# An attention, expert and LoRA kernel: products over 128 rows, maxima turned in f32, and another order around two waits

## The diff under test

Every product of the first attention now spans 128 rows of the array. The units read QA and KA over all 128 rows. KB has two copies, one for each half of the heads, with the other 64 rows zeroed by GpSimd at the start. Z and the selector `sel` have 128 rows: the maxima lie on rows 0 to 15 and 32 to 47, the 77 keys on 64 to 127 and 16 more places below, the rest are zeroed through rows of the selector that hold zeros. The mask, the padding and the selector are loaded in several transfers for it, after GpSimd has filled a part with ones.

The maxima are transposed in f32. ScalarE copies them into Z as bf16, and VectorE subtracts to make the low part. `pair_scores` is split into `pair_keys` and `pair_mask`, and in batch 0 the first two chunks' key products and the queries of batch 1 stand around the transposes of the maxima. Three of four value transposes move from the units of batch 0 into its chunks. The normalizations before queries (batches 1 to 3) and before the experts (batches 0 to 2) move from VectorE to ScalarE. The addition of the flags moves from GpSimd into VectorE's context products. In the expert tiles the transposes of the hidden tile stand between gate and up, and the orders on ScalarE and VectorE follow.

```diff
@@ layout
+LO = 32
+KEY_ROWS = ((P // 2, 0, P // 2), (LO + H, P // 2, SK - P // 2))
+SHIFT_ROWS = ((0, 96, H), (LO, 96 + H, H))
+ZERO_ROWS = ((H, SK, LO - H), (LO + H + SK - P // 2, SK + LO - H, 96 - SK - LO + H))
+X_AT, NORM_AT = {(0, 7): 2, (1, 2): 3}, {(0, 5): 2, (0, 9): 3}
-        kq_lo = sb("kq_lo", [P, 2 * HW], F32R)
+        kq_lo = sb("kq_lo", [P, 4 * HW], F32R)
-        KB = kq_lo[:, 0:2 * HW].rearrange("p (b h k) -> p b h k", b=2, k=SK)
+        KB = kq_lo[:, :].rearrange("p (b u h k) -> p b u h k", b=2, u=2, k=SK)
@@ loads
-            sp_eng.dma_start(maskt, mask_t).then_inc(mask_in, 16)
-            sp_eng.dma_start(padi[:, :], pad_t).then_inc(mask_in, 16)
-            sp_eng.dma_start(sel[:, :], select).then_inc(sel_in, 16)
+            sp_eng.wait_ge(ones_done, 2)
+            for to, at, m in KEY_ROWS:
+                sp_eng.dma_start(maskt[to:to + m], mask_t[at:at + m]).then_inc(mask_in, 16)
+                sp_eng.dma_start(padi[to:to + m, :], pad_t[at:at + m]).then_inc(mask_in, 16)
+            for to, at, m in (*KEY_ROWS, *SHIFT_ROWS, *ZERO_ROWS):
+                sp_eng.dma_start(sel[to:to + m, :], select[at:at + m]).then_inc(sel_in, 16)
@@ GpSimd
+            for n in range(2):
+                rows_ = slice(P // 2 * (1 - n), P // 2 * (2 - n))
+                pool.wait_ge((ones_done, kb_zero)[n], 2 - n)
+                pool.memset(KB[rows_, :, n, :, :].bitcast(F32), 0.0).then_inc(kb_zero, 1)
-                pool.tensor_tensor(KB[:, b % 2, :, :], spread(keys_lo[:, b, 0:SK].bitcast(F32), 1, HALF),
-                                   spread(own, 2, SK), ALU.mult).then_inc(kb_done, 1)
+                for n in range(2):
+                    rows_ = slice(P // 2 * n, P // 2 * (n + 1))
+                    pool.tensor_tensor(KB[rows_, b % 2, n, :, :], spread(keys_lo[rows_, b, 0:SK].bitcast(F32), 1, HALF),
+                                       spread(own[rows_, :], 2, SK), ALU.mult).then_inc(kb_done, 1)
+                    pool.wait_ge(kb_done, 2 * b + n + 1)
-                for t in range(b * TB, (b + 1) * TB):
-                    ins = pool.tensor_scalar(X[:, t, :], X[:, t, :], flags[:, t:t + 1], None, ALU.add)
@@ ScalarE
-                act.activation(Z[96:96 + 2 * H, b, :], T1[0:2 * H, 0:S // 2].bitcast(BF16), ACT.Copy).then_inc(t1_freed, 1)
+                act.activation(Z[0:H, b, :], T1[0:H, :], ACT.Copy).then_inc(shift_high, 1)
+            def norm_early(n, slot):
+                b = n % B
+                act.wait_ge(offset_early, n)
+                for t in range(TB):
+                    ins = act.activation(XN[:, slot, t, :], X[:, b * TB + t, :], ACT.Identity,
+                                         bias=offset[:, n, t:t + 1], scale=rstd[:, n, t:t + 1])
+                ins.then_inc(ln_done, 1)
             def step(i, k):
+                if k < ST:
+                    silu(i, k)
                 if 1 <= k <= ST:
                     ht_copy(i, k - 1)
-                if k < ST:
-                    silu(i, k)
@@ VectorE
-                then(dve.tensor_copy(shift[:, :, 0:H], negmax[:, :, :]))
-                dve.tensor_tensor(shift[:, :, H:2 * H], negmax[:, :, :], shift[:, :, 0:H], ALU.subtract).then_inc(shift_done, 1)
+            def shift_low(b):
+                dve.wait_ge(shift_high, b + 1)
+                dve.tensor_tensor(Z[LO:LO + H, b, :], T1[0:H, :], Z[0:H, b, :], ALU.subtract).then_inc(t1_freed, 1)
@@ TensorE
-                keys = KA[rows_, b % 2, half, h0 % HALF:h0 % HALF + GH, :].rearrange("p h k -> p (h k)")
-                pe.matmul(o, QA[rows_, b % 2, half, t * P:(t + 1) * P], keys, start=True, stop=False)
-                pe.matmul(o, Z[0:96, b, t * P:(t + 1) * P], sel[0:96, h0 * SK:(h0 + GH) * SK], start=False, stop=True)\
+                keys = KA[:, b % 2, half, h0 % HALF:h0 % HALF + GH, :].rearrange("p h k -> p (h k)")
+                pe.matmul(o, QA[:, b % 2, half, t * P:(t + 1) * P], keys, start=True, stop=False)
+                pe.matmul(o, Z[:, b, t * P:(t + 1) * P], sel[:, h0 * SK:(h0 + GH) * SK], start=False, stop=True)\
                     .then_inc(a_filled, 1)
             def turn_shift(b):
-                pe.wait_ge(shift_done, b + 1)
+                pe.wait_ge(a_freed, a_job("max", b, UNITS - 1) + 1)
                 for t in range(TB):
-                    ins = pe.transpose(T1[0:2 * H, t * P // 2:(t + 1) * P // 2].bitcast(BF16), shift[:, t, :], ident_bf[:, :])
+                    ins = pe.transpose(T1[0:H, t * P:(t + 1) * P], negmax[:, t, :], ident)
-            def pair_scores(b, c):
+            def pair_keys(b, c):
...
-                second = KB[rows_, u, :, :].rearrange("p h k -> p (h k)")[:, at:at + m]
+                second = KB[:, u, half, :, :].rearrange("p h k -> p (h k)")[:, at:at + m]
                 pe.matmul(o, first, QA[:, u, half, :], start=True, stop=False, skip_group_check=True)
-                pe.matmul(o, second, QA[rows_, u, half, :], start=False, stop=False, skip_group_check=True)
-                pe.matmul(o, sel[:, pair_at(c):pair_at(c) + m], Z[:, b, :], start=False, stop=True,
+                pe.matmul(o, second, QA[:, u, half, :], start=False, stop=False, skip_group_check=True)
+            def pair_mask(b, c):
+                n, m = NC * b + c, rows_of(c)
+                if c == 0:
+                    pe.wait_ge(t1_freed, t1("shift", b) + 1)
+                pe.matmul(ringB[n % 2][0:m, :], sel[:, pair_at(c):pair_at(c) + m], Z[:, b, :], start=False, stop=True,
                           skip_group_check=True).then_inc(b_filled, 1)
...
+            pair_keys(0, 0)
+            pair_keys(0, 1)
             turn_shift(0)
+            queries(1)
             for b in range(B):
                 for c in range(NC):
-                    pair_scores(b, c)
-                    if c == 0 and b + 1 < B:
+                    if (b, c) not in ((0, 0), (0, 1)):
+                        pair_keys(b, c)
+                    pair_mask(b, c)
+                    if c == 0 and 1 <= b < B - 1:
                         queries(b + 1)
...
+                    if b == 0 and c in (1, 3, 5):
+                        turn_values((c + 1) // 2)
...
             def step(i, k, e):
+                if k < ST:
+                    half_up(i, k, e[k], 0)
                 if 1 <= k <= ST:
                     turn_hidden(i, k - 1)
                 if k < ST:
-                    gate_up(i, k, e[k])
+                    half_up(i, k, e[k], 1)
```

More of the change, by code:

```diff
@@ L69, in pair_at @@
     return c // NH * HW + c % NH * CH
-T0_USES = [("x", 0), ("x", 1), ("x", 2), ("o", 0), ("x", 3), ("y", 0)] + [(k, b) for b in (1, 2, 3) for k in ("o", "y")]
-T1_USES = ([("flags", 0), ("shift", 0), ("shift", 1), ("wo", 0), ("shift", 2), ("logits", 0), ("wo", 1), ("shift", 3)]
+T0_USES = ([("x", 0), ("x", 1), ("v", 1), ("x", 2), ("x", 3), ("o", 0), ("y", 0)]
+           + [(k, b) for b in (1, 2, 3) for k in ("o", "y")])
+T1_USES = ([("flags", 0), ("shift", 0), ("v", 1), ("v", 2), ("v", 3), ("shift", 1), ("wo", 0), ("shift", 2), ("logits", 0), ("wo", 1), ("shift", 3)]
            + [("logits", 1), ("wo", 2), ("logits", 2), ("wo", 3), ("logits", 3)])
@@ L162, in xattn_moe_xattn_lora_kernel @@
         power = sb("power", [P, TB])
-        offset = sb("offset", [P, 2 * B, TB])
+        offset = sb("offset", [P, 4 * B, TB])
         negmax = sb("negmax", [P, TB, H])
-        shift = sb("shift", [P, TB, 2 * H], BF16)
         O = sb("O", [P, TB, D])
@@ L235, in xattn_moe_xattn_lora_kernel, with value_piece @@
         KA = kq_hi[:, :].rearrange("p (b u h k) -> p b u h k", b=2, u=2, k=SK)
-        KB = kq_lo[:, 0:2 * HW].rearrange("p (b h k) -> p b h k", b=2, k=SK)
+        KB = kq_lo[:, :].rearrange("p (b u h k) -> p b u h k", b=2, u=2, k=SK)
         own = pl[:, HM:HM + HALF]
         ident_bf = tab[:, IDB:IDB + P]
+        def value_piece(b, c):
+            if c < NH - 1:
+                return (accs[0] if b == 0 else T1)[0:CH, c * D:(c + 1) * D]
+            return ringB[0][0:CH, 0:D] if b == 0 else T0[0:CH, (b - 1) * D:b * D]
         def half_tiles(n):
@@ L270, in xattn_moe_xattn_lora_kernel @@
         values_filled, values3_done, experts_done = sem("values_filled"), sem("values3_done"), sem("experts_done")
-        keys_filled, keys_hi_done, keys_lo_done, ka_done, kb_done = (
-            sem(n) for n in ("keys_filled", "keys_hi_done", "keys_lo_done", "ka_done", "kb_done"))
+        keys_filled, keys_hi_done, keys_lo_done, ka_done, kb_done, kb_zero = (
+            sem(n) for n in ("keys_filled", "keys_hi_done", "keys_lo_done", "ka_done", "kb_done", "kb_zero"))
         t0_filled, t0_copied, x_lo_done = sem("t0_filled"), sem("t0_copied"), sem("x_lo_done")
@@ L276, in xattn_moe_xattn_lora_kernel @@
         b_filled, exp_done, pv_done = sem("b_filled"), sem("exp_done"), sem("pv_done")
[L277 to L279 removed]
+        v_filled, v_done, o_first, o_done = (sem(n) for n in ("v_filled", "v_done", "o_first", "o_done"))
```

(82 more changed lines are left out.)

106 lines of the change are left out of this document (49 added, 57 removed).

## What the kernel has to compute

```python
# stage 1: attention over 77 context rows, 16 heads of 8 numbers
scores = einsum('bhqd,bhkd->bhqk', qh, kh) / sqrt(8)
scores = where((padding_mask != 0) & (attn_mask != 0), scores, -inf)
x = x + softmax(scores) @ vh @ Wo.T + bo            # q from layernorm(x)
# stage 2: 8 experts, the best 2 of each row, on layernorm(x)
h = silu(xf @ w_gate) * (xf @ w_up);  out += weight * (h @ w_down)
# stages 3 and 4: attention over the same context with one head, then a LoRA layer
```

## Where the time went without the edit

| What | us |
|---|---|
| median of 3 runs (lowest, highest) | 455.69 (454.98, 456.08) |
| span of the profiled execution | 455.0 |
| TensorE busy (PE) | 388.9 (85%) |
| VectorE busy (DVE) | 190.9 (42%) |
| ScalarE busy (ACT) | 140.7 (31%) |
| GpSimd busy (POOL) | 168.4 (37%) |

### One profiled run, no edit

The page is one execution under the profiler, slowest core; times in us unless marked ns, Lnnn a source line. Parts: engine busy times, 40 slices in busy tenths (PEclk is TensorE's granted clock), DMA queues, the critical chain, the costliest instruction groups (busy, mean ns, idle before and its releaser), DMA issues.

```text
span 455.0 us, 5672 instructions
## 1 busy us (share of the span) xinstructions
PE 388.9 (85%) x1791; PEld 286.3 (63%) x1792; DVE 190.9 (42%) x624; ACT 140.7 (31%) x285; POOL 168.4 (37%) x186
## 2 busy tenths in 40 slices
PE   2797999999999999999971779999999998059665
PEld 2454556766667675677761358888888887038664
DVE  4862434132431313211447724343343343495764
ACT  4202311321123111223310235444444444057512
POOL 3710129220611105102311746666666653360720
PEclk9755755575555555556955599999999999666668
DMA  8600002110230000200000011111111120600002
GB/s 226 222 1 1 0 0 84 56 46 0 76 89 0 1 0 0 69 1 0 24 23 1 1 40 42 41 46 40 40 46 40 40 42 29 190 3 0 0 25 69
DMA packets 20932, 18.85 MB, mean 41 GB/s; under 512 B 2179, under 2 KB 17283, under 8 KB 20912
## 3 DMA queue, kind: packets, MB, share of 16 engines
q1 hardware_dynamic: 18416, 13.48, 10.0%
q0 software_dynamic: 2496, 5.12, 4.2%
HBM read 13.94 MB, written 4.65 MB: 41 GB/s over the span
## 4 chain that ended last, share of the span: by engine, by line
PE 78%; DVE 7%; issue 5%; DMA 4%; POOL 3%; ACT 2%; SPq 1%; DVEq 0%; ACTq 0%; POOLq 0%
PE ps_acc L1270 12%; PE ps_T L1481 8%; PE ps_A L1230 7%; PE ps_B L1257 6%; PE ps_acc L1490 5%; PE ps_B L1258 5%; PE ps_A L1231 5%; PE ps_B L1256 5%; PE ps_A L1170 3%; PE ps_A L1171 3%; PE ps_A L1172 3%; PE ps_B L1170 2%; PE ps_B L1172 2%; PE ps_B L1171 2%; PE ps_T L1547 2%
## 5 line engine op out<-in xcount | busy, mean ns | idle before, releaser
L1270 PEld LDWEIGHTS ps_acc<-sb_vblk,sb_probs 124*128 124x128 f32 (+1 forms) x320 | 63.8, 291 | 1.3 <-issue 0.6
L801 DVE TENSOR_REDUCE sb_negmax<-ps_A 128x4 f32<-128x308 f32 x64 | 31.0, 500 | 78.8 <-PE ps_A L1231 78.5
L567 ACT ACTIVATE sb_probs<-ps_B 124x512 f32<-124x512 f32 (+1 forms) x40 | 23.9, 597 | 129.9 <-PE ps_B L1258 129.9
L1270 PE MATMUL ps_acc<-sb_vblk,sb_probs 124*128 124x27 f32 (+1 forms) x320 | 61.2, 345 | 0.0
L1058 DVE TENSOR_TENSOR sb_work<-sb_work,ps_B 128x512 f32<-128x512 f32 x39 | 26.8, 687 | 72.2 <-PE ps_B L1172 54.7
L471 POOL DMA_INDIRECT expert_rows<-sb_work,sb_didx x39 | 38.4, 984 | 38.0 <-DVE sb_work L1065 38.0
L464 POOL DMA_INDIRECT sb_work<-normed_rows,sb_gidx x39 | 38.1, 976 | 15.7 <-issue 11.3
L385 POOL TENSOR_SCALAR sb_rstd<-sb_mv 128x4 f32<-128x4 f32 x15 | 3.6, 239 | 104.7 <-DVE sb_mv L733 104.3
L1481 PE MATMUL ps_T<-sb_down_w,sb_TF 128*128 x312 | 41.4, 276 | 0.6 <-DVE sb_work L1065 0.6
L1481 PEld LDWEIGHTS ps_T<-sb_down_w,sb_TF 128*128 128x128 f32 x312 | 37.9, 191 | 4.5 <-issue 1.0
L1230 PE MATMUL ps_A<-sb_kq_hi,sb_QA 64*128 64x308 f32 x64 | 37.4, 584 | 1.9 <-DVE sb_negmax L801 1.6
(11 more groups left out here) (261 smaller groups left out, 666.9 us busy)
## 6 DMA issues: line engine op xcount, KB each, us to landing
sb_work<-in_w_gate SPq DMA_DIRECT2D x8, 256.0 KB, 5.9
sb_work<-in_w_up SPq DMA_DIRECT2D x8, 256.0 KB, 2.9
sb_down_w<-in_w_down SPq DMA_DIRECT2D x8, 256.0 KB, 3.6
sb_work<-expert_rows SPq DMA_DIRECT2D x8, 256.0 KB, 4.8
sb_X<-in_x SPq DMA_DIRECT2D x4, 256.0 KB, 6.1
normed_rows<-sb_XN SPq DMA_DIRECT2D x4, 256.0 KB, 2.5
out<-sb_X SPq DMA_DIRECT2D x4, 256.0 KB, 2.3
sb_work<-normed_rows,sb_gidx POOLq DMA_INDIRECT x39, 2.5
```

What stands on the lines that cost most here:

```text
L801: dve.tensor_reduce(negmax[:, t, h0:h0 + GH], ringA[job % 2][:, 0:GH * SK].rearrange("p (h k) -> p h k", k=SK), AX_X, ALU.max, negate=True ...
L1270: ins = pe.matmul(accs[t // 2][:, a:a + 3 * OC], probs[0:m, n % 3, t * P:(t + 1) * P], vblk[0:m, b, c, :], start=(c == 0 and t % 2 == 0), ...
```

## Forecast, written ahead of the run

The prediction took TensorE alone, at a granted clock of 1.2 GHz, to bound the first attention. Its terms summed as 455.7 - 65 + 5 + 1 - 1 - 2, about 394 us, with a range of 370 to 432.

## On the chip

The kernel now needs 20.2% less time.

| Kernel | us, median | ratio to before (95% interval) |
|---|---|---|
| before | 455.88 (454.98 to 458.55, 4 runs) | |
| changed | 363.89 (359.49 to 364.73, 4 runs) | 0.7979 (0.7909 to 0.8049) |

A forecast was written before the change was run, and what follows sets the result against it.

The forecast's parts named there:

- The main cause: First attention: products filling half the array's rows hold the clock at 1.2 GHz; with 128 rows it holds 2.4 GHz.
- The evidence it started from: Kernel before: clock 0.99 from 90 to 96 us at 128-row queries, 0.50 with narrow units, 1.00 in the unitless last batch.
- A product costs nothing more for its extra rows, so what changes is the clock.: First attention: widening to 128 rows leaves a product's cost alone and acts through the clock, giving back some 65 us.
- The factor 0.6: First attention: a batch takes about 0.6 of its time once the clock holds 2.4 GHz.
- The stretch of 164 us: First attention, from about 48 to 212 us: the part said to speed up, giving back some 65 us.
- New waits: First attention: waits for the maxima and short returns to clock 0.50 cost perhaps 5 us.
- The filled shift wait: A wait for the shift, now filled with other work, returns about 1 us.
- the start's zeroing and transfers: Start of the kernel: the extra zeroing and transfers cost 1 us.
- The expert order: Expert tiles: the new order gives about 2 us in all.
- The 0.75 us in 30: Expert tiles: TensorE is busy for 29.25 of 30 us at clock 1.00, so the new order gives at most this.

## Looking back

### Why the prediction was right in its cause and wrong in its size

**The main cause.** The attention ran at 1.2 GHz with TensorE fully busy, because many of its products used 64 or 96 rows of the array. Widening these products alone, with no other edit, took the kernel from 455.3 to 370.8 us, and putting only the key products of the changed kernel back on 64 rows took it to 458.9 us, its clock to 0.54 in the window from 130 to 170 us. The prediction named the rows as the cause, and that was right. How much of the clock's rise comes from the rows themselves, and how much from the weight loads that no longer stand in the open (below), was not separated. Alone, and from 0.50, a block of 64-row products without gaps stayed at 0.50 and one of 128-row products rose, so rows count for something.

**The evidence it started from.** Part of it was misread. The prediction took the window at 0.99, from 90 to 96 us, for the queries' products, and the fall at 96 us for the return of the narrow units. In the trace of the kernel before the last of the queries' products starts at 89.3 us, and the units are back at 91.5:

```profile
89.29 0.39 PE L1172 MATMUL ps_A<-sb_T_hi,sb_first_w 128*128 128x512 f32 x1
...
91.52 0.41 PE L1230 MATMUL ps_A<-sb_kq_hi,sb_QA 64*128 64x308 f32 x1
```

So the clock rose behind the queries' products, which ran from 87.0 us on, and narrow products then ran at full clock for over 4 us before it fell. It also read that the units hold the clock down, since the last batch, which has none, reached 1.00. With only the units widened the kernel took 405.4 us and its last batch ran at 0.50. The pair scores' second product over 64 rows matters too: with that one widened alone the kernel took 399.1 and 429.8 us. The cause was right, but these rows did not prove it.

**"A product costs nothing more for its extra rows, so what changes is the clock."** This is the step that failed. The prediction took 65 us from it; the stretch with the exponentials gave 83 and the start 9. Wide products cost nothing more (0.43 us at 0.50 with 64 rows as with 128, each behind its like), but it missed that a narrow product between wide ones costs more than a wide one. At the same 0.50 clock a unit takes 0.92 us when narrow and 0.54 when wide, and the three products of a pair chunk 1.92 and 1.44, because a weight load of another width is not hidden behind the product that runs. The 48 units and 40 chunks of the 184 us in which the exponentials run come to 48 x 0.38 + 40 x 0.48, an estimate of 37 us if all of it were at 0.50. So somewhat under half of the 83 us that this stretch gave is this, and the rest is the clock. No run separates the two fully, since each raises the other.

**The factor 0.6.** The prediction let a batch take 0.6 of its time. That lay between the weighing product's listed duration (378 ns against 263, 0.70), which overlaps its neighbours, and the 0.42 of the fastest window. In the chain of waits eight weighing products take 1.54 us at 0.50 and 0.81 at 1.00, a factor of 0.53, and the three chunk products fall from 1.92 to 0.76 us, 0.40, by both effects. The stretch as a whole took 101.1 us in place of 184.0, a factor of 0.55, waits included.

**The stretch of 164 us.** The factor was applied to the time from 48 to 212 us. That was cut too short. It left out the units of batch 0, which lie before it: the first exponential started at 33.3 us and not at 42.2, 8.9 us gained. The exponentials span 184 us and not 164. With the measured factor the forecast stretch would have given 164 x 0.45, 74 us, and the full one gives 83.

**New waits.** About 5 us were allowed for VectorE's maxima and for returns to 0.50. This was too little. In the stretch of the exponentials TensorE was never idle before (184.0 us of 184.0). Now it is idle for 5.9 us, as this row shows (length of the stretch, TensorE's busy time, and near the end the clock, 0.97):

```profile
33.30:134.40 101.10, 95.24 (x635) 78.88 (x633) 50.40 (x147) 49.49 (x87) 41.54 (x38) 0.97 0.17 50
```

It waits 2.2 us for queries, 1.7 for maxima and 1.9 for the normalized rows and their low parts. From 37 to 44 us the clock is back at 0.50, an estimate of 3.4 us more (half of 6.8). The factor of 0.55 holds both.

**The start.** The filled shift wait was forecast to return 1 us, and the moved values and normalizations nothing. The first exponential comes 3.6 us earlier than in the kernel with only the rows widened: before it TensorE is idle for 10.3 us and not 15.4, at a mean clock of 1.00 and not 0.83. How much of this is the shift wait was not tried, nor was the 1 us for the start's zeroing and transfers measured by itself. The changed kernel is 6.1 us shorter in its profiled execution than that one, although it loses 3.2 us in the experts. The exponentials' stretch is 5.8 us shorter at nearly the same idle time (5.9 and 5.6 us), because the kernel with only the rows widened returned to 0.50 from 65 to 82 us. Which of the moves keeps the clock up was not tried.

**The expert order.** It was forecast to give 2 us and costs 3. (The 0.75 us in 30 that TensorE was idle are 2.9 us over the 115.5 us of the tiles, so 2 was an estimate within them.) With the old order in the changed kernel, the stretch of the expert tiles took 115.9 us and not 118.6. The transposes between gate and up split them, so that twice in a tile a gate or up product follows short products, and there the next one starts 0.32 us later and not 0.23. The forecast counted TensorE's idle time and not what an order costs in busy time. The total does not settle it (360.1 against 363.9 us, with overlapping intervals), but the stretches split cleanly by the order in nine traces: 115.2 to 116.0 us in five, 118.3 to 118.9 in four.

**Busy share and few rows.** In the kernel before the clock was 0.50 from 240 to 250 us, where TensorE was busy for 1.5 us of 10, but also from 130 to 170 us, where it was busy for all 40. The Trainium skill, TensorE: Matmul & The Clock Gate, section What's actually happening, says that the clock follows how busy TensorE has been. The first window agrees, the second does not. Products over 64 rows, one behind the other, took 0.23 us each at 1.00, as did those over 128, and where the widths alternate both took 0.42. The Trainium skill, same page, section Why this matters for your kernels, says that a product over 32 rows takes the time of one over 128. The runs, with 64 rows, agree for one width in a row and disagree where widths alternate.

### What to carry to other kernels

Read the granted clock beside the busy share. Where TensorE is full and the clock is 0.50, look for products that use part of the rows, and let them span all rows, with zeros or operands that are there anyway: the pace per product of 64 and of 128 rows was the same (0.43 us at 0.50), and the clock could rise. A product whose width differs from its neighbour's also loses its hidden weight load, which shows as a weight load that starts together with its product. List what ran in a window before naming it as the cause of the clock there. Take a speed-up from starts in the chain of waits, not from listed durations of overlapping products, and over the whole stretch that the cause touches.

### What was not expected of the hardware

- Full rows with few columns did not raise the clock: 64 products of 128 rows and 160 columns, 13 us without an idle gap in the view, stayed at 0.50 (one execution). Their weight loads alone fill the 13 us.
- Raising and holding differ, in one execution each. From 0.50, 48 dense products of 64 rows stayed there for 20 us. Once the clock was 1.00, 64 such products held it for 14 us, and 48 that alternate for 20 us. But in the kernel before, it fell from 0.99 to 0.50 at 96 us under the mix of narrow and weighing products.
- The changed kernel's second product multiplies 64 rows of zeros, and the clock was 1.00 all the same. Whether zeros count as much as other numbers was not separated: in all these kernels the keys' blocks are zero outside the eight rows of each head, so most of the numbers there are zeros in any case.
- With one part of the products widened the same program took 399.1 and 429.8 us, at mean clocks of 0.813 and 0.744.
- The first gate or up product behind short products (transposes or down products, 0.11 us each) holds up the next by 0.09 us. Its weight load starts only 0.02 us ahead of it (177.97 and 177.99 us in the changed kernel with the old expert order), where that of the next one starts 0.24 us ahead.
